# Two transformer layers on one core: the stage between the two expert loops, reordered

## The chip, the cores and the metric

One core of one Trainium2 chip runs the whole program in one launch. The metric is device time in microseconds (us), the median of the runs. "Clock" below is the clock granted to TensorE, as a share of 2.4 GHz; 0.50 is 1.2 GHz.

## The reference, cut to what matters

Batch 2, sequence 1024, 128 channels, all float32: 2048 tokens. Each of four blocks adds to the residual x.

```python
x = x + _L0_attn_ref(_layernorm(x), ...)   # linear attention, convolution, projection
x = x + _L0_ffn_ref(_layernorm(x), ...)    # 8 experts, top 2, hidden 512, gelu
x = x + _L1_attn_ref(_layernorm(x), ...)   # gated linear recurrence
x = x + _L1_ffn_ref(_layernorm(x), ...)    # 8 experts, top 2, hidden 256, gated
...
def _L1_attn_ref(x, Wa, Wx, ba, bx, Lam):
    r = sigmoid(x @ Wa + ba); i = sigmoid(x @ Wx + bx); a = sigmoid(Lam)
    at = a * exp(-r * log(8.0))
    bt = sqrt(1.0 - at * at) * (i * x)
    y[t] = at[t] * y[t-1] + bt[t]          # along the sequence, each batch by itself
...
def _L1_ffn_ref(x, router_scale, router_w, gating_w, linear_w, per_expert_scale):
    logits = (x * rsqrt(mean(x*x) + 1e-6) / sqrt(128) * router_scale) @ router_w
    probs = softmax(logits); renorm = sum of the top-2 probs, or 1 where that is not above 0
    combine = top-2 probs / renorm * per_expert_scale
    out = sum over the top-2 experts of combine * (gelu(x @ g0) * (x @ g1)) @ linear
```

## The kernel before, in words

Tokens stand in 16 tiles of 128 (`TILES`), four groups of four (`GROUPS`), two batches of eight tiles (`BT`) or two groups (`BG`). Every engine has its own instruction list, written out by hand; the engines meet only at semaphores, and an instruction that waits holds up all that stands behind it on its engine. TensorE is PE, VectorE DVE, ScalarE ACT, GpSimd POOL, SyncE SP.

Each layer ends in an expert loop (`pe_ffn`, `dve_ffn`, `act_ffn`, `pool_ffn`, `sp_ffn`). For it each batch is routed: DVE picks the top two experts of every token (`dve_route`), PE counts ranks within the experts (`pe_rank`), DVE makes the row numbers (`dve_slots`) and the weights (`dve_weights`), and ACT and DVE write the normed rows (`row_norm`, `rows_rest`; `act_second` copies them for the second expert). POOL then sends the rows of a batch to HBM, sorted by expert, in 16 indirect DMAs (`pool_scatter`, L305), 32 for both batches, and after these, on the same queue, one for each of the 39 tiles of the loop (`pool_ffn`, L313). `dve_table` works out where each tile lies; the first 9 tiles hold rows of batch 0 alone. SP loads 9 of them once batch 0 is sent, and the rest (`LOTS[2]` on, L253) only when all of batch 1 is sent. At the end of a loop SP loads its results in four loads (L264), one for each group, into `Q` and `K`.

The change lies mostly between the loops, in the recurrence block of layer 1. For each group, before:

- PE adds x, `K` and `Q` by three matmuls with the identity (`residual`, L858 to L860) into bank g; DVE takes the statistics from the bank (`summed`, L1158, L1160), ACT copies the sum back to `X`.
- ACT takes the deviation, DVE scales (`scale`), DVE or ACT norms (`norm_in`), PE turns it (`turned_in`, L872), ACT copies it out to `XNT`, PE makes the two gate products (`gate_products`, L881, L882) and the part of the logits that is known already (`old_in`, L889).
- ACT: two tanh (`gates`, L555, L557), two exponentials (`decay`: L562 for a squared, L565 for a), a square root (`scale_in`, L569).
- DVE: `gated_in` (L1353), a product (L1358) and the scan (L1365) in `recurrence`; PE turns the result back (`scanned`, L901) and makes the rest of the logits (`new_logits`, L914); DVE adds (`added`, L1371) and takes statistics; ACT takes two deviations (`deviation3`), DVE scales (`scale3`).

ACT's functions come in tables; changing from the square root to tanh or exp or back shows as an ACT_TABLE_LOAD, and tiny activations into `WARM` call for one ahead of need. `spin(n)` is n matmuls of ones on PE (L688) that compute nothing. In the trace a matmul and its weight load stand as two records each.

PE's order between the loops:

```python
spin(60, bank[7])
residual(0..3); spin(10, bank[7])
turned_in(0); turned_in(1); gate_products(0); gate_products(1); old_in(0)
turned_in(2); turned_in(3); pe.wait_ge(s["xr"], GROUPS); spin(20, bank[3])
scanned(0); new_logits(0); scanned(1); new_logits(1)
old_in(1); gate_products(2); gate_products(3)
pe.wait_ge(s["xc"], 2); spin(12, bank[3]); pe_rank(pe, 1, 0); spin(30, bank[3])
scanned(2); new_logits(2); scanned(3); new_logits(3)
pe.wait_ge(s["i"], GROUPS); spin(20, bank[6]); pe_rank(pe, 1, 1); spin(30, bank[6])
```

## Time and profile before

| | |
|---|---|
| median of 3 runs | 335.34 us (331.14 to 335.77) |
| the profiled execution | 333.54 us, its span 331.4 us |
| mean clock of TensorE | 0.917 |
| busy share of the span | PE 85%, DVE 54%, POOL 45%, ACT 43% |
| the chain that ended last | PE 45%, POOL 19%, issue 12%, DVE 10%, ACT 6%, DMA 5% |

The span runs from the first to the last instruction; the profiled execution took 2.1 us more than that. On the time axis of the trace layer 0 is routed from 37 to 97 us, its expert loop ends at 161 us, the stage between the loops is at 161 to 245 us, and the second loop runs from there to 317 us, with 14 us behind it for the last loads, sums and stores.

### The profile page before, as it was taken

Reading aid. Unit: us, or ns where it says so; the run is one execution under the profiler, and the core shown is the slowest. Engines: PE = TensorE matmul, PEld = TensorE weight load, DVE = VectorE, ACT = ScalarE, POOL = GpSimd, SP = SyncE. Lnnn points to the kernel's source line nnn. Section 1 sums busy time; section 2 is a strip of 40 time slices with the busy share of each in tenths; the row PEclk is TensorE's granted clock in tenths of the full one; section 3 lists DMA queues with packets and bytes.
Section 4 is the critical chain, followed back from the end, with each engine's and each line's share of the span. In section 5 each row is a group of like instructions: output and inputs, shape, how many; then the busy total and the mean of one; then the engine's idle time right before and its main releaser. Section 6 shows DMA issues by size and latency. Waiting matters only on the chain.

```text
span 331.4 us, 7281 instructions
## 1 busy us (share of the span) xinstructions
PE 282.1 (85%) x2142; PEld 261.5 (79%) x2142; DVE 177.6 (54%) x643; ACT 143.7 (43%) x331; POOL 150.5 (45%) x178
## 2 busy tenths in 40 slices
PE   7789869974999999999999997997859689999800
PEld 7679748973899999999994686697848589999800
DVE  1868985587143434444103549498863436555405
ACT  5363572161344444444301591952504436666500
POOL 4000037707777554554400000037777777777720
PEclk9699969999699999999999998799787979999965
DMA  7899101101524222211070000001126143332137
GB/s 211 161 369 407 63 17 56 51 8 51 146 89 130 82 72 66 67 41 36 1 255 0 0 2 0 2 9 50 56 72 162 60 124 95 86 91 63 39 123 257
DMA packets 29702, 30.42 MB, mean 92 GB/s; under 512 B 4927, under 2 KB 23754, under 8 KB 29666
## 3 DMA queue, kind: packets, MB, share of 16 engines
q1 hardware_dynamic: 24400, 21.16, 22.0%
q0 software_dynamic: 4544, 8.47, 7.3%
q10 hardware_dynamic: 722, 0.34, 0.5%
q8 instruction: 19, 0.31, 0.4%
q14 instruction: 17, 0.14, 0.2%
HBM read 18.31 MB, written 12.55 MB: 93 GB/s over the span
## 4 chain that ended last, share of the span: by engine, by line
PE 45%; POOL 19%; issue 12%; DVE 10%; ACT 6%; DMA 5%; ACTq 1%; SPq 1%; POOLq 0%; DVEq 0%
POOL expert_out L313 11%; PE bank L653 10%; PE bank L663 10%; POOL slots L305 9%; PE bank L688 6%; PE bank L792 2%; DMA BQ<-expert_out 2%; PE bank L725 2%; DMA XS<-slots 1%; PE bank L646 1%; PE bank L775 1%; PE bank L732 1%; PE bank L881 1%; PE bank L738 1%; PE bank L859 1%
## 5 line engine op out<-in xcount | busy, mean ns | idle before, releaser
L305 POOL DMA_INDIRECT slots<-PBF,SL x64 | 65.6, 1026 | 125.3 <-DVE PBF L1039 56.9
L313 POOL DMA_INDIRECT expert_out<-YS,XS x78 | 81.1, 1040 | 40.5 <-DVE YS L1108 25.9
L653 PE MATMUL bank<-XT,WS 128*128 128x128 f32 x624 | 87.8, 286 | 1.5 <-ACT XT L383 1.2
L653 PEld LDWEIGHTS bank<-XT,WS 128*128 128x128 f32 x624 | 80.1, 201 | 3.2 <-DVE WS L1102 2.5
L663 PE MATMUL bank<-W,H 128*128 x468 | 66.0, 278 | 0.6 <-DVE H L1114 0.6
L688 PEld LDWEIGHTS bank<-ONES 128*128 128x128 f32 x496 | 62.1, 207 | 3.5 <-issue 2.5
L688 PE MATMUL bank<-ONES 128*128 128x128 f32 x496 | 63.1, 291 | 1.1 <-POOL QUART L330 1.1
L663 PEld LDWEIGHTS bank<-W,H 128*128 128x128 f32 x468 | 59.6, 195 | 0.9 <-issue 0.8
L1102 DVE COPY WS<-W 128x512 f32 x78 | 34.0, 436 | 32.7 <-issue 29.1
L383 ACT ACTIVATE XT<-bank 128x128 f32<-128x128 f32 x78 | 21.4, 274 | 41.9 <-PE bank L646 41.5
L411 ACT ACTIVATE H<-bank 128x512 f32<-128x512 f32 x39 | 23.3, 597 | 24.9 <-PE bank L653 24.9
L646 PE MATMUL bank<-IDENT,XS 128*128 128x128 f32 x78 | 22.2, 290 | 12.8 <-DMA XS<-slots 12.8
L1108 DVE TENSOR_SCALAR YS<-bank,XS 128x128 f32<-128x128 f32 x39 | 13.7, 351 | 31.5 <-PE bank L663 30.1
L1114 DVE TENSOR_TENSOR H<-bank,G 128x256 f32<-128x256 f32 x39 | 16.5, 424 | 20.4 <-PE bank L663 10.2
L415 ACT ACTIVATE G<-bank 128x256 f32<-128x256 f32 x39 | 15.0, 384 | 20.9 <-PE bank L653 20.2
L646 PEld LDWEIGHTS bank<-IDENT,XS 128*128 128x128 f32 x78 | 11.7, 150 | 13.5 <-issue 8.5
L421 ACT ACTIVATE YS<-bank,XS 128x128 f32<-128x128 f32 x39 | 14.4, 368 | 3.8 <-PE bank L663 1.4
L1158 DVE BATCH_NORM_STATS2 ST<-bank 128x6 f32<-128x128 f32 x16 | 3.6, 283 | 16.9 <-PE bank L860 16.9
L792 PE MATMUL bank<-WKX,O 128*128 128x136 f32 x96 | 11.5, 279 | 0.0
L792 PEld LDWEIGHTS bank<-WKX,O 128*128 128x128 f32 x96 | 11.3, 190 | 0.0
L1158 DVE BATCH_NORM_STATS2 ST<-X 128x6 f32<-128x128 f32 x48 | 10.6, 281 | 0.3
L383 ACT ACTIVATE X<-bank 128x512 f32<-128x512 f32 x4 | 2.4, 600 | 19.1 <-DVE MV L1160 19.1
(226 smaller groups left out, 325.6 us busy)
## 6 DMA issues: line engine op xcount, KB each, us to landing
W<-in_wpack SPq DMA_DIRECT2D x14, 512.0 KB, 10.9
XS<-slots SPq DMA_DIRECT2D x78, 65.0 KB, 2.0
BQ<-expert_out SPq DMA_DIRECT2D x8, 512.0 KB, 6.3
slots<-PAD SPq DMA_DIRECT2D x32, 65.0 KB, 3.9
expert_out<-YS,XS POOLq DMA_INDIRECT x78, 2.4
X<-in_x SPq DMA_DIRECT2D x4, 256.0 KB, 6.5
slots<-PBF,SL POOLq DMA_INDIRECT x64, 2.5
out<-X SPq DMA_DIRECT2D x4, 256.0 KB, 2.9
```

What stands on the lines that cost most here:

```text
L305: nc.gpsimd.indirect_dma_start(slots_d[l][:, :], bass.IndirectOffsetOnAxis(SL[:, l, t, k:k + 1], 0), PB[:, k, t, :], None).then_inc(s[f"sc ...
L313: nc.gpsimd.indirect_dma_start(ys_d[l][:, :], bass.IndirectOffsetOnAxis(XS[a % NXS][:, CH:CH + 1].bitcast(i32), 0), YS[a % NYS][:, :], Non ...
L383: nc.scalar.activation(dst, src, ACT.Copy).then_inc(s[sm], 1)
L411: nc.scalar.activation(H[a % 2][:, :], bank[2 + a % 3][:, :], ACT.Gelu).then_inc(s["gel"], 1)
L415: nc.scalar.activation(G0[a % 2][:, :], bank[2 + a % 3][:, 0:HID1], ACT.Gelu_apprx_tanh).then_inc(s["gel"], 1)
L646: nc.tensor.transpose(bank[a % 2][:, 0:P], XS[a % NXS][:, 0:CH], IDENT[:, :]).then_inc(s["xt_ps"], 1)
L653: last = nc.tensor.matmul(bank[2 + a % 3][:, ks], WS[a % 2][:, ks], XT[a % 2][:, :], start=True, stop=True)
L663: last = nc.tensor.matmul(bank[5 + a % 2][:, 0:CH], H[a % 2][:, k * P:(k + 1) * P], down_w[:, bass.ds(e, 1), k, :], start=(k == 0), stop=( ...
L688: mm(free[:, 0:P], ONES[:, :], ONES[:, :], start=True, stop=True)
L792: last = mm(piece_bank[p][:, i * PX:(i + 1) * PX], O[:, b, at:at + P], WKX[:, k, :], start=(k == 0), stop=(k == 2))
L1102: V.tensor_copy(WS[a % 2][:, :].unsqueeze(1), up_w[:, bass.ds(e, 1), :]).then_inc(s["staged"], 1)
L1114: V.tensor_tensor(H[a % 2][:, 0:HID1], bank[2 + a % 3][:, HID1:2 * HID1], G0[a % 2][:, :], ALU.mult).then_inc(s["gated"], 1)
```

## The change

- **Sum of the residual.** Batch 0 (groups 0 and 1) is now summed by DVE, two additions for each group as its load lands, with its statistics from `X`. PE sums batch 1 (groups 2 and 3) alone. Batch 1 is normed from its banks, and ACT copies it back to `X` later, behind `scale_in`. Banks are dealt out anew to suit.
- **Fillers.** `spin` between the loops: 60, 10, 20, 12, 30, 20 and 30 become 36, none, 16, none, 24, 16 and 44; the one ahead of the first expert loop goes from 20 to 28. PE no longer waits for `xc` ahead of the ranks of batch 0.
- **Decay of batch 0.** ACT makes one exponential in place of two; DVE squares it (`squared`). An exp table is called for ahead of `gates(0)`.
- **Routing of layer 1.** `scale3` moves from ahead of the logits to behind `max_index`. The products with the per-expert scale move from `dve_weights` to `dve_route`, ahead of the scaling that ACT's exponential waits for; the guard against a zero sum becomes one instruction in place of four. `dve_weights` goes ahead of `dve_slots`. ACT norms three rows, takes the exponential, then norms two more. `act_second(1, 0)` goes ahead of `decay(2)`; an exp table is called for before batch 1's rows.
- **POOL** also waits for the normed rows (`rown`, `rowd`) ahead of a batch's first indirect DMA.
- **Layer 0.** `act_second(0, 0)` moves behind `squares_q(2)`.

```diff
@@ -186,9 +186,9 @@
         t3_bank = [bank[4], bank[5], bank[4], bank[5]]
-        r_bank = [bank[6], bank[0], bank[6], bank[0]]
-        i_bank = [bank[7], bank[1], bank[7], bank[1]]
-        yT_bank = [bank[2], bank[3], bank[2], bank[3]]
+        r_bank = [bank[6], bank[0], bank[6], bank[2]]
+        i_bank = [bank[7], bank[1], bank[7], bank[3]]
+        yT_bank = [bank[0], bank[1], bank[0], bank[1]]
@@ -298,6 +298,8 @@
             pool.wait_ge(s[f"row_{l}"], b + 1)
+            pool.wait_ge(s["rown"], BATCH * l + b + 1)
+            pool.wait_ge(s["rowd"], BATCH * l + b + 1)
@@ -478,12 +480,12 @@
-            def row_norm(first, end, ln=1):
+            def row_norm(first, end, ln=1, told=True):
...
                                         bias=NB[:, ln, t:t + 1])
-                    if t + 1 == end:
+                    if told and t + 1 == end:
@@ -516,10 +518,10 @@
             act_exps(act, 0, 0)
-            act_second(act, 0, 0)
...
             squares_q(2)
+            act_second(act, 0, 0)
@@ -535,7 +537,7 @@
             def summed(g):
-                act.wait_ge(s["ag2"], TG * (g + 1))
+                act.wait_ge(s["norm2"], g)
@@ -559,6 +561,9 @@
                 act.wait_ge(s["t3_ps"], g + 1)
+                if g < BG:
+                    a_.activation(Q[:, g], Q[:, g], ACT.Exp, scale=-0.5 * LN8, bias=LB[:, 0:1]).then_inc(s["e"], 1)
+                    return
@@ -576,39 +581,41 @@
                 a_.activation(SD[:, 3, sl], MV[:, 3, sl, 1], ACT.Sqrt, bias=LNE[:, :]).then_inc(s["sd3"], 1)
-            summed(0)
-            summed(1)
...
             turned_in(0)
-            summed(2)
             turned_in(1)
-            summed(3)
             deviation(2, BT, TILES)
+            a_.activation(WARM[:, 6:7], ONES[:, 0:1], ACT.Exp)
...
             decay(1)
-            a_.activation(WARM[:, 6:7], ONES[:, 0:1], ACT.Sqrt)
+            a_.activation(WARM[:, 7:8], ONES[:, 0:1], ACT.Sqrt)
...
             scale_in(1)
+            summed(2)
+            summed(3)
...
             deviation3(0)
-            row_norm(0, 5, 3)
-            a_.activation(WARM[:, 7:8], ONES[:, 0:1], ACT.Exp)
+            a_.activation(WARM[:, 8:9], ONES[:, 0:1], ACT.Exp)
+            row_norm(0, 3, 3, False)
             act_exps(act, 1, 0)
+            row_norm(3, 5, 3)
...
             gates(3)
+            act_second(act, 1, 0)
...
             decay(3)
-            a_.activation(WARM[:, 8:9], ONES[:, 0:1], ACT.Sqrt)
+            a_.activation(WARM[:, 6:7], EPSC[:, :], ACT.Sqrt)
...
             scale_in(3)
-            act_second(act, 1, 0)
             deviation3(1)
-            row_norm(BT, BT + 5, 3)
+            a_.activation(WARM[:, 7:8], EPSC[:, :], ACT.Exp)
+            row_norm(BT, BT + 3, 3, False)
             act_exps(act, 1, 1)
+            row_norm(BT + 3, BT + 5, 3)
@@ -844,14 +851,14 @@
             pe_rank(pe, 0, 1)
-            spin(20, bank[6])
+            spin(28, bank[6])
             pe_ffn(pe, 0)
-            spin(60, bank[7])
+            spin(36, bank[7])
...
-                if g == 0:
+                if g == BG:
@@ -874,10 +881,10 @@
                 pe.wait_ge(s["t3"], g + 1)
-                if g == 1:
-                    pe.wait_ge(s["xr"], 2)
-                elif g >= 2:
-                    pe.wait_ge(s["i"], g - 1)
+                if g == 2:
+                    pe.wait_ge(s["i"], 1)
+                elif g == 3:
+                    pe.wait_ge(s["xr"], BG)
@@ -893,7 +900,7 @@
                 if g < 2:
-                    pe.wait_ge(s["xr"], GROUPS)
+                    pe.wait_ge(s["i"], 2)
@@ -914,9 +921,8 @@
                 last.then_inc(s["new_ps"], 1)
-            for g in range(GROUPS):
-                residual(g)
-            spin(10, bank[7])
+            residual(2)
+            residual(3)
@@ -924,8 +930,8 @@
             turned_in(3)
-            pe.wait_ge(s["xr"], GROUPS)
-            spin(20, bank[3])
+            pe.wait_ge(s["i"], 1)
+            spin(16, bank[7])
@@ -933,22 +939,20 @@
             gate_products(3)
-            pe.wait_ge(s["xc"], 2)
-            spin(12, bank[3])
             pe_rank(pe, 1, 0)
-            spin(30, bank[3])
+            pe.wait_ge(s["i"], GROUPS)
+            spin(24, bank[7])
...
             new_logits(3)
-            pe.wait_ge(s["i"], GROUPS)
-            spin(20, bank[6])
+            spin(16, bank[6])
             pe_rank(pe, 1, 1)
-            spin(30, bank[6])
+            spin(44, bank[6])
...
-        def dve_route(v, l, b, chain):
+        def dve_route(v, l, b, chain, scaled=None):
@@ -967,6 +971,8 @@
                 plain(V.max_index(I8[:, l, t], V8[:, l, t], LG[:, l, t]))
+            if scaled:
+                scaled()
@@ -981,6 +987,11 @@
             link(less)
+            if l == 1:
+                spp = SPS[:, b]
+                link(V.tensor_tensor(spp, OH[:, l, sl],
+                                     PES.unsqueeze(1).unsqueeze(1).to_broadcast(full), ALU.mult))
+                plain(V.tensor_reduce(PR[:, l, sl, 6:8], spp, AX.X, ALU.add))
@@ -1021,21 +1032,13 @@
             if l == 1:
-                link(V.tensor_scalar(pr[:, :, 6:7], pr[:, :, 4:5], 0.0, None, ALU.is_gt))
-                link(V.tensor_tensor(pr[:, :, 4:5], pr[:, :, 4:5], pr[:, :, 6:7], ALU.mult))
-                link(V.tensor_scalar(pr[:, :, 6:7], pr[:, :, 6:7], -1.0, 1.0, ALU.mult, ALU.add))
-                link(V.tensor_tensor(pr[:, :, 4:5], pr[:, :, 4:5], pr[:, :, 6:7], ALU.add))
+                link(V.scalar_tensor_tensor(pr[:, :, 4:5], pr[:, :, 4:5], 0.0, pr[:, :, 4:5], ALU.is_le, ALU.add))
...
                 link(V.tensor_tensor(prob, prob, pr[:, :, 5:6].to_broadcast(two), ALU.mult))
-
-                spp = SPS[:, b]
-                link(V.tensor_tensor(spp, OH[:, l, sl],
-                                     PES.unsqueeze(1).unsqueeze(1).to_broadcast(full), ALU.mult))
-                link(V.tensor_reduce(pr[:, :, 6:8], spp, AX.X, ALU.add))
@@ -1329,14 +1332,22 @@
             def summed(g):
-                v.wait_ge(s["xr_ps"], g + 1)
+                if g < BG:
+                    sl = slice(g * TG, (g + 1) * TG)
+                    q, k = (y[:, g].rearrange("p (t c) -> p t c", t=TG) for y in (Q, K))
+                    v.wait_ge(s[f"yl{g}_0"], 16)
+                    then(V.tensor_tensor(X[:, sl], X[:, sl], k, ALU.add))
+                    then(V.tensor_tensor(X[:, sl], X[:, sl], q, ALU.add))
+                    stats(2, g * TG, (g + 1) * TG)
+                    return
+                v.wait_ge(s["xr_ps"], g - 1)
...
                 v.wait_ge(s["rs2"], g // BG + 1)
-                v.wait_ge(s["xr"], g + 1)
                 for t in range(g * TG, (g + 1) * TG):
-                    ins = V.tensor_scalar(XN[:, t, :], xrow(t), MV[:, 2, t, 0:1], RSTD[:, 2, t:t + 1],
+                    src = xrow(t) if g < BG else bank[g][:, t % TG * P:(t % TG + 1) * P]
+                    ins = V.tensor_scalar(XN[:, t, :], src, MV[:, 2, t, 0:1], RSTD[:, 2, t:t + 1],
@@ -1351,6 +1362,11 @@
                 V.scalar_tensor_tensor(K[:, g], K[:, g], 1.0, XNT[:, g], ALU.add, ALU.mult).then_inc(s["gi"], 1)
+
+            def squared(g):
+                v.wait_ge(s["e"], g + 1)
+                a = Q[:, g].rearrange("p (t c) -> p t c", t=TG)
+                V.tensor_tensor(XN[:, g * TG:(g + 1) * TG], a, a, ALU.mult).then_inc(s["e2"], 1)
@@ -1368,6 +1384,8 @@
                 v.wait_ge(s["yT"], g + 1)
+                if g >= BG:
+                    v.wait_ge(s["xr"], g - 1)
@@ -1401,17 +1419,18 @@
             gated_in(1)
+            squared(0)
+            squared(1)
...
             chain = [0]
-            scale3(0)
             logits(0)
-            dve_route(v, 1, 0, chain)
+            dve_route(v, 1, 0, chain, lambda: scale3(0))
             rows_rest(0, 3)
+            dve_weights(v, 1, 0, chain)
             dve_slots(v, 1, 0, chain)
-            dve_weights(v, 1, 0, chain)
@@ -1420,12 +1439,11 @@
             added(3)
-            scale3(1)
             logits(1)
-            dve_route(v, 1, 1, chain)
+            dve_route(v, 1, 1, chain, lambda: scale3(1))
             rows_rest(1, 3)
+            dve_weights(v, 1, 1, chain)
             dve_slots(v, 1, 1, chain)
-            dve_weights(v, 1, 1, chain)
```

## Rows read from the trace of the kernel before

**Rows 1.** Chain that ended last, 155 to 265 us: start, length, what.

```profile
161.06 13.40 PE bank L688 x120
174.46 0.86 PE bank L858 x2
...
240.89 1.35 POOL slots L305
```

**Rows 2.** Timeline, start of the second loop's later tiles on PE.

```profile
266.10 0.48 PE L646 MATMUL bank<-IDENT,XS 128*128 128x128 f32 x1 [4.07 <-DMA XS<-slots]
```

**Rows 3.** Layer 0 by the timeline: ACT, PE, DVE, POOL, each about batch 1.

```profile
42.71 1.06 ACT L383 ACTIVATE PBF<-PBF 128x1024 f32<-128x1024 f32 x1 [0.58 <-DVE PBF L1272]
...
45.55 2.08 PE L725 MATMUL bank<-WQKV,XNT 128*128 128x128 f32 x8 [3.18 <-ACT XNT L383]
...
53.28 0.69 DVE L1223 TENSOR_TENSOR VR<-bank,VR 128x512 f32<-128x512 f32 x1 [2.02 <-PE bank L738]
...
75.08 0.96 POOL L305 DMA_INDIRECT slots<-PBF,SL  x1 [9.05 <-DVE SL L1003]
```

**Rows 4.** Tile BQ on SP, the first three of four loads: issue, time to landing.

```profile
L264 SPq DMA_DIRECT2D BQ<-expert_out x3: 595/612/623, 164.7 to 166.0; - x3
...
DMA to landing us min/median/max: 4.5/6.5/7.2
```

**Rows 5.** Timeline of DVE: statistics of a group, and the additions at the kernel's end.

```profile
184.80 0.89 DVE L1158 BATCH_NORM_STATS2 ST<-bank 128x6 f32<-128x128 f32 x4 [0.23 <-PE bank L860]
185.72 0.38 DVE L1160 BATCH_NORM_AGGREGATE MV<-ST 128x2 f32<-128x6 f32 x4
...
322.48 0.69 DVE L1133 TENSOR_TENSOR X<-X,BQ 128x512 f32<-128x512 f32 x1 [9.09 <-DMA BQ<-expert_out]
```

**Rows 6.** Windows over a wait of PE and after it: length, busy (instructions) by engine, PEclk.

```profile
77.60:82.30 4.70, 0.00 (x0) 0.00 (x0) 3.42 (x7) 0.00 (x0) 3.79 (x4) 0.94 0.21 60
82.40:88.50 6.10, 5.39 (x23) 4.76 (x24) 0.97 (x3) 1.65 (x5) 4.88 (x5) 0.50 0.64 152
...
199.00:204.50 5.50, 3.70 (x34) 3.61 (x33) 5.36 (x14) 0.89 (x2) 0.00 (x0) 1.00 0.00 0
204.60:211.40 6.80, 6.80 (x15) 3.70 (x16) 5.87 (x46) 4.77 (x12) 0.00 (x0) 0.50 0.00 0
```

**Rows 7.** Timeline of batch 0, from its turning to its first scan.

```profile
186.83 1.04 PE L872 MATMUL bank<-IDENT,XN 128*128 128x128 f32 x8
...
189.73 1.28 ACT L555 ACT_TABLE_LOAD   x1
...
193.68 1.28 DVE L1353 SCALAR_TENSOR_TENSOR BQ<-BQ,XNT 128x512 f32<-128x512 f32 x2
...
196.20 1.28 ACT L592 ACT_TABLE_LOAD   x1
...
199.07 1.23 DVE L1365 TENSOR_TENSOR_SCAN O<-BQ 128x512 f32<-128x512 f32 x1
```

**Rows 8.** Timeline of batch 0's routing, its sending, and ACT's work for batch 1.

```profile
206.55 0.20 DVE L1387 RECIPROCAL RSTD<-SD 128x8 f32<-128x8 f32 x1 [0.56 <-ACT SD L578]
...
206.94 0.22 DVE L1381 TENSOR_TENSOR LG<-bank,LA 128x64 f32<-128x64 f32 x1
...
210.80 0.67 ACT L555 ACTIVATE BQ<-bank,HB 128x512 f32<-128x512 f32 x1
...
215.70 0.23 DVE L1000 TENSOR_TENSOR SP<-bank,EBASE 128x64 f32<-128x64 f32 x1 [4.32 <-PE bank L631]
...
217.36 1.32 ACT L569 ACTIVATE XN<-XN,QUART 128x512 f32<-128x512 f32 x2
...
220.31 1.36 POOL L305 DMA_INDIRECT slots<-PBF,SL  x1 [56.86 <-DVE PBF L1039]
...
221.47 1.23 DVE L1365 TENSOR_TENSOR_SCAN O<-BQ 128x512 f32<-128x512 f32 x1
```

**Rows 9.** Timeline of DVE, batch 1's row numbers.

```profile
235.53 0.29 DVE L1003 TENSOR_REDUCE SL<-SPP 128x16 int32<-128x128 f32 x1
```

## Prediction

> **What bounds the kernel now.** I read the chain that ended last first, and in it the stage between the loops; then the timeline of each engine in that stage, the landings of the loads, and windows of the granted clock. After the first expert loop it runs through 60 fillers of TensorE (13.40 us, 0.2233 each) and then through the identity matmuls of the residual, 12 at 0.86 us, on PE [rows 1]. It goes on through turning, gates, decay, scan and routing to POOL's 32 indirect DMAs. From the first of batch 1, at 240.89, it is POOL until SP may load the later tiles; PE has waited 4.07 us for these when it goes on at 266.10 [rows 1, 2]. From there to the end PE works tile after tile. So a microsecond counts between the loops only if batch 1's rows are sent a microsecond earlier: the 25.2 us from 240.89 to 266.10 and all behind it move as a block. POOL does batch 0's 16 DMAs first, 20.6 us from 220.31 to 240.89 [rows 1, 8], with nothing between, so both batches have to come earlier.
>
> **Layer 0.** Behind `act_exps` ACT now goes straight to `squares_k(2)`; the copy (1.06 us, with 0.58 of waiting ahead of it) comes behind `squares_q(2)`. PE's keys of group 3 stood 3.18 us waiting for ACT's XNT; these come about 1.5 us earlier, and DVE's group 3 product, which stood 2.02 us waiting for PE, with them [rows 3]. PE runs at 0.50 of the clock after that wait, so by when the clock comes back the gain is 1.5 to 2.4 us: DVE's 2.02 and, an estimate, 0.4 that it gets ahead before. A low end of 0 stays, if the fillers in between take the gain. I take **2.0**. POOL doesn't take it back: it is idle 9.05 us ahead of layer 0's batch 1 [rows 3]. The copy is wanted only for POOL's ninth DMA, some 10 us after its first, so moving it costs nothing. The eight more fillers ahead of the loop (1.8 us) end before its first tile, for which PE waits 4.7 us now [rows 6]; without that cover they would cost 1.8. POOL's two new waits are met earlier by DVE and ACT and cost nothing in either layer; behind them on POOL stand only the same DMAs.
>
> **Start of the stage** (all times on the axis of the old trace, as if the first loop ended where it did). The loads of groups 0, 1 and 2 are issued at 164.7, 165.3 and 166.0 and land 4.5, 6.5 and 7.2 us later: 169.2, 171.8, 173.2 [rows 4]. Now the residual starts at 174.46, behind the fillers [rows 1]. After: DVE sums group 0 from 169.2 with two additions of 0.69, statistics of 0.89 and 0.38 [rows 5], together 2.7; it is done at 171.9, and with group 1 at 174.6. Deviation, scaling and norms add some 2, so the input of `turned_in(0)` stands at about 176.6. DVE has nothing to do there today, as no residual stands before 174.46 [rows 1], so its 2.8 us of additions cost no other work anything.
>
> PE is the later one. Its 36 fillers end at 161.06 + 36 x 0.2233 = 169.1, it waits 4.1 us for group 2's load, and then does six matmuls of 0.86 (5.2 us). Before its first tile PE waits 4.7 us with the clock falling at the end of it, and 6.1 us of work follow at 0.50 [rows 6]. A wait of 4.1 us should do the same. At 1.0 throughout the residual ends at 178.4, at 0.50 throughout at 183.5; I take the row's way, 5.5 us low and then high: **180.9**. `turned_in(0)` follows at once, now at 186.83 [rows 7]: 5.9 earlier. Here a rule of the Trainium skill speaks against the cut of the fillers ("TensorE: Matmul & The Clock Gate", section on HAM oscillation): a gap between groups of matmuls, such as a wait for a load, lets the clock fall, and the next group starts cold. The row at 77.6 agrees. But the trace has more than the rule: at 204.6 the clock fell to 0.50 for 6.8 us though PE had no long gap and was busy 3.70 of the 5.50 us before, with transposes and eight-column logits [rows 6]. By the rule alone `gate_products(2)` would stay fast; by the row they start slow. I go by the row.
>
> **To the first scan.** From turning to `gated_in` takes 193.68 - 186.83 = 6.85 [rows 7]; the instructions are the same, so `gated_in` starts at 187.75, two of them take 1.28, and the new `squared` 0.69 like the additions: 189.7. ACT by its side: statistics 1.3 and deviation 0.3 behind the residual, table 1.5, then from gates to the next table 5.2 (the first load ends at 191.01, the next starts at 196.20 [rows 7]) less two exponentials of some 0.7, and 1.5 for that table: 189.2. The two meet; squaring on DVE takes 1.4 from ACT and is there when ACT wants it. ACT makes as many table loads as before; the two copies to `X` (0.6 each) go behind `scale_in`, where ACT waits for DVE's statistics, and are done by 193, some 7 us ahead of `gate_products(3)`, which waits for them. The new banks, SP's list and the told flag change nothing. `scale_in` 0.66, product 0.69: first scan at **191.1**, against 199.07 [rows 7], 7.9 earlier.
>
> **Batch 0's routing.** Before, DVE was free at 205.99 (206.55 less 0.56 of waiting for ACT), did `scale3` in 0.39, then 4.44 us from the logits at 206.94 to the end of its rows (215.70 less 4.32), and then waited 4.32 for the ranks, which PE held behind gate products and fillers [rows 8]. POOL started 4.61 after 215.70. After: the 0.56 is hidden by `max_index`; the scale products add 0.6 ahead of the rows (two like L1003's 0.29 [rows 9]) and leave `dve_weights`, which also loses three small instructions of 0.2. So 0.39 + 4.44 + 0.6 + (4.61 - 1.2) = 8.8 us behind 205.99 - 7.9: POOL starts at **206.9** against 220.31. The ranks have to be there when DVE reaches `dve_slots`, at about 205. PE gets to them past `old_in(1)` and four matmuls of gates: at high clock at 203, at low clock up to 206.6. `dve_weights` ahead of `dve_slots` gives that cover; gone, up to 1.8 of POOL's start is lost, and batch 1 decides anyway.
>
> **Batch 1.** ACT now does exponential, two rows, gates, copy, decay. DVE finishes its own rows at 203.5; I estimate ACT to be through its two at 203.7. From gates to `scale_in` it took 217.36 - 210.80 = 6.56 [rows 8], the copy adds 1.06 [rows 3]: 211.3. Half of 1.32 and a product of 0.69 later comes the scan, at **212.7** against 221.47, 8.8 earlier. DVE, which was late there before, is done with slots and gates at 206.5 and waits. What is late next is ACT. If the gate products come slow, ACT loses up to 0.7. Row numbers ended at 235.82 [rows 9]; less 0.56, plus 0.6, plus weights and POOL's reaction (4.61 less the slots' 0.9, less 1.2: 2.5), less 8.8: POOL starts batch 1 at **229.6** against 240.89. Batch 0 frees it at 206.9 + 20.6 = 227.5. So the sending moves by **11.3**. The slot table comes some 10 earlier, so the early tiles still end ahead of the later ones, of PE's wait of 4.07 [rows 2] some 2.5 stay, and the block moves by 11.3. The 44 fillers ahead of the loop (9.8 us, 11.5 with a slow stretch) end about when its first tile lands.
>
> **Sum.** 2.0 + 11.3 = 13.3 us. The profiled execution took 333.54, its span 331.4 and 2.1 around it: 320.2. The median of the runs lies 1.8 above it, 335.34: **322.0**. Two per cent, what a measurement of this kernel can tell from no change, is 6.7 us: 328.6.
>
> **Rivals.**
> - *The clock holds over the residual, or layer 0 gives all.* The residual then ends at 178.4, 2.5 earlier, and layer 0 gives 0.4 more: 319 or less. Against it stands the wait of 4.1 us. Chance 0.12.
> - *Layer 0's gain is lost in its fillers and the residual runs low throughout*: 2.0 and 2.6 less, 326.6; and some 1.7, an estimate, if more of PE's restart on the later tiles falls into a low stretch like that of [rows 6]: 328.3. Chance 0.13.
> - *The waits only move.* ACT's new order (rows, gates, copy, decay in one queue) keeps batch 1's scan where it was, and batch 0's earlier start merely leaves POOL idle: only layer 0's 2.0 stay, 333. For it: POOL's 32 DMAs go without a break today. Against it: DVE, not ACT, was late for that scan, and all that feeds ACT comes 6 to 13 us earlier. Also here: the reorder doesn't act because the loads decide; but group 0 lands 5.3 us ahead of today's residual. Chance 0.07.
> - *Slower: TensorE at 1.2 GHz over the whole stage*, as the fillers that remain don't bring it up. Residual to 183.5, turning, gates and old logits 5 us more: the first scan at 199, as today. The 16 fillers then take 7.1 and hold up `scanned(0)`; old logits and gates slow put ACT's gates of batch 1 at about 221 and its scan at 228, 6 later than today; the 24 fillers (10.7) hold `scanned(2)` to 233, and batch 1 is sent at about 245, 4 later than now: 339.5. It decides from where the clock stays low past the residual and until `scanned(2)`, some 50 us; two low stretches of 6.8 us are paid above. For it: each low stretch makes PE later. Against it: no row has one longer than 6.8 us. Chance 0.03. By the skill's rule as told above, every wait of PE in this stage would start a low stretch; that is this case, 339.5.
>
> **How the numbers follow.** The forecast has 0.65, by itself 319 to 325. The range goes from 322.0 less 0.4, 2.5 and the 1.8 between median and profiled execution, **317**, to the second rival's 328.3, **328.5**; outside it lie the third and fourth rivals and a little of the first. Faster by over 2%: 0.65 + 0.12 + 0.13 = 0.90; within 2%: 0.07; slower: 0.03.
>
> **What would show it.** Residual of two groups on PE starting near 173 behind a wait of about 4 us, slow at first; DVE's additions at 169 and 172; first scan 16 us ahead of POOL's first DMA; a wait of 2 us of POOL between the batches; an idle DVE of 4 us ahead of batch 1's product with ACT as releaser; layer 0's batch 1 sent 2 us earlier. The prediction is wrong if the ranks come later than 207, if ACT reaches batch 1's gates later than 206, or if the clock stays low past the residual.

## The result, and the profile after

| | before | after |
|---|---|---|
| median, us | 333.24 (4 runs, 331.12 to 335.77) | 316.23 (4 runs, 315.3 to 316.5) |
| profiled execution, span | 333.54, 331.4 | 316.50, 314.5 |
| TensorE's mean clock | 0.917 | 0.916 |

The ratio is 0.9478, 95% interval 0.9427 to 0.9529: faster by 17 us. The forecast was 322.0 (317.0 to 328.5); the time lies 0.8 below the range. Of the 5.8 us between forecast and result, 2.1 come from the median of before, which was 335.34 with three runs. A ratio leaves out executions over 1.5% above the fastest of their kernel (two of the four of loop_spin20, one of the six of rank_between); a median doesn't.

I read both traces from one mark, M: the start of POOL's last result DMA of the first loop (162.46 before, 158.68 after). All before it is layer 0.

**Layer 0.** Timeline of PE, DVE and POOL after the change, where [rows 3] stood:

```profile
43.52 2.08 PE L732 MATMUL bank<-WQKV,XNT 128*128 128x128 f32 x8 [1.54 <-ACT XNT L385]
...
50.24 0.69 DVE L1226 TENSOR_TENSOR VR<-bank,VR 128x512 f32<-128x512 f32 x1
...
72.03 0.96 POOL L307 DMA_INDIRECT slots<-PBF,SL  x1 [6.52 <-DVE SL L1014]
```

PE's wait of 3.18 is 1.54, DVE's of 2.02 is gone, batch 1 is sent 3.05 earlier, the mark 3.78.

**Start of the stage.** Timeline of PE and DVE:

```profile
165.20 0.69 DVE L1339 TENSOR_TENSOR X<-X,BQ 128x512 f32<-128x512 f32 x1 [7.34 <-DMA BQ<-expert_out]
...
169.21 1.65 PE L865 MATMUL bank<-X,IDENT 128*128 128x512 f32 x2 [3.90 <-DMA BQ<-expert_out]
...
173.56 1.02 PE L865 MATMUL bank<-X,IDENT 128*128 128x512 f32 x2
...
176.13 1.04 PE L879 MATMUL bank<-IDENT,XN 128*128 128x128 f32 x8
...
186.38 1.23 DVE L1381 TENSOR_TENSOR_SCAN O<-BQ 128x512 f32<-128x512 f32 x1
```

DVE adds at the landing of group 0; PE waits 3.90 for group 2 and does it slowly; turning is 17.45 behind M (before 24.37, [rows 7]), the first scan 27.70 (before 36.61).

**Routing and sending.** Timeline of DVE, PE and POOL:

```profile
193.22 0.19 DVE L1399 TENSOR_TENSOR LG<-bank,LA 128x64 f32<-128x64 f32 x1
...
197.87 0.40 PE L631 MATMUL bank<-M,NLOWER 128*128 128x64 f32 x2
...
199.96 0.21 DVE L1011 TENSOR_TENSOR SP<-bank,EBASE 128x64 f32<-128x64 f32 x1
...
201.10 1.29 POOL L307 DMA_INDIRECT slots<-PBF,SL  x1 [41.44 <-DVE SL L1014]
...
206.81 0.69 DVE L1374 TENSOR_TENSOR BQ<-BQ,XN 128x512 f32<-128x512 f32 x1 [4.66 <-ACT XN L574]
...
221.83 0.95 POOL L307 DMA_INDIRECT slots<-PBF,SL  x1 [0.30 <-issue]
223.15 0.95 POOL L307 DMA_INDIRECT slots<-PBF,SL  x1 [0.36 <-DVE SL L1014]
...
245.14 1.19 POOL L315 DMA_INDIRECT expert_out<-YS,XS  x1 [0.30 <-issue]
...
248.43 0.48 PE L653 MATMUL bank<-IDENT,XS 128*128 128x128 f32 x1 [4.17 <-DMA XS<-slots]
...
298.43 0.98 POOL L315 DMA_INDIRECT expert_out<-YS,XS  x1 [0.31 <-issue]
```

The ranks are ready before DVE asks for them (before, DVE waited 4.32, [rows 8]). POOL goes from batch 0 to batch 1 with a gap of 0.36, where 0.30 is its gap between any two DMAs, and no gap is longer up to the last result. PE waits 4.17 for its tenth tile, the first of the later ones, as before (4.07, [rows 2]). Between the two profiles batch 0's start moved 19.2 us (220.31 to 201.10), the last result 17.9, the span 16.9.

Here the count of my prediction shows its fault. The rows of before:

```profile
239.63 0.96 POOL L305 DMA_INDIRECT slots<-PBF,SL  x1 [0.30 <-issue]
240.89 1.35 POOL L305 DMA_INDIRECT slots<-PBF,SL  x1 [0.30 <-issue]
242.54 0.96 POOL L305 DMA_INDIRECT slots<-PBF,SL  x1 [0.30 <-issue]
...
262.99 1.12 POOL L313 DMA_INDIRECT expert_out<-YS,XS  x1 [0.30 <-issue]
...
316.32 0.98 POOL L313 DMA_INDIRECT expert_out<-YS,XS  x1 [0.31 <-issue]
```

From 220.31 to 261.72 there are 32 DMAs; the 16th starts at 240.89, so batch 1 begins at 242.54, not at 240.89 as I took from [rows 1]. One batch takes 22.2 us, not 20.6. From the first result to the last it takes 53.33 before and 53.29 after, with no gap of POOL above 0.31 in either. That POOL sets this pace doesn't follow from it (experiment 7).

The 16.9 us, by marks: layer 0 3.78; M to batch 1's first DMA 15.61 (80.08 to 64.47); from there to the end 2.49 *given back* (88.86 to 91.35): 1.54 until the first result, 0.99 behind the last. By PE's tenth tile the 2.49 divide so: 1.72 from batch 1's first DMA to that tile (23.56 before, 25.28 after; 1.37 of it because the sixteen DMAs took longer, 20.55 from the first start to the last in place of 19.18), 0.22 less for PE's thirty later tiles, and the 0.99.

### The profile page after: what moved, and what is told of

Same layout as the page of the kernel before. It is cut to its first block, busy times and chain, and to the rows that moved or that the text cites. A ratio compares the mean times of both kernels' runs of the same rounds, so it can differ in the third digit from the quotient of the medians.

```text
span 314.5 us, 7104 instructions
## 1 busy us (share of the span) xinstructions
PE 267.3 (85%) x2054; PEld 250.4 (80%) x2054; DVE 179.3 (57%) x643; ACT 141.3 (45%) x329; POOL 151.3 (48%) x178
## 3 DMA queue, kind: packets, MB, share of 16 engines
q1 hardware_dynamic: 24400, 21.16, 23.6%
## 4 chain that ended last, share of the span: by engine, by line
PE 38%; POOL 17%; DVE 17%; issue 12%; DMA 8%; ACT 6%; SPq 1%; ACTq 1%; POOLq 0%; DVEq 0%
POOL expert_out L315 12%; PE bank L660 10%; PE bank L670 10%; POOL slots L307 6%; DMA BQ<-expert_out 4%; PE bank L799 3%; DVE ST L1161 2%; PE bank L732 2%; DVE I L973 2%; DMA expert_out<-YS,XS 1%; PE bank L782 1%; PE bank L653 1%; DMA XS<-slots 1%; PE bank L745 1%; PE bank L739 1%
## 5 line engine op out<-in xcount | busy, mean ns | idle before, releaser
L307 POOL DMA_INDIRECT slots<-PBF,SL x64 | 66.5, 1039 | 107.0 <-DVE SL L1014 88.7
L660 PE MATMUL bank<-XT,WS 128*128 128x128 f32 x624 | 85.0, 280 | 1.5 <-ACT XT L385 1.3
L660 PEld LDWEIGHTS bank<-XT,WS 128*128 128x128 f32 x624 | 77.7, 196 | 2.5 <-DVE WS L1105 1.2
L695 PE MATMUL bank<-ONES 128*128 128x128 f32 x420 | 57.5, 305 | 3.5 <-ACT BQ L559 2.4
L695 PEld LDWEIGHTS bank<-ONES 128*128 128x128 f32 x420 | 56.5, 220 | 4.9 <-ACT BQ L559 2.5
L448 ACT ACTIVATE SD<-MV,LNE 128x4 f32<-128x4 f32 (+1 forms) x8 | 2.4, 295 | 23.5 <-DVE MV L1163 23.4
L1161 DVE BATCH_NORM_STATS2 ST<-X 128x6 f32<-128x128 f32 x56 | 12.4, 280 | 0.4
L799 PEld LDWEIGHTS bank<-WKX,O 128*128 128x128 f32 x96 | 11.3, 190 | 0.0
L1136 DVE TENSOR_TENSOR X<-X,BQ 128x512 f32<-128x512 f32 x4 | 2.7, 687 | 10.8 <-DMA BQ<-expert_out 10.8
## 6 DMA issues: line engine op xcount, KB each, us to landing
W<-in_wpack SPq DMA_DIRECT2D x14, 512.0 KB, 11.3
```

The costliest lines, as they stand in the source:

```text
L307: nc.gpsimd.indirect_dma_start(slots_d[l][:, :], bass.IndirectOffsetOnAxis(SL[:, l, t, k:k + 1], 0), PB[:, k, t, :], None).then_inc(s[f"sc ...
L660: last = nc.tensor.matmul(bank[2 + a % 3][:, ks], WS[a % 2][:, ks], XT[a % 2][:, :], start=True, stop=True)
L695: mm(free[:, 0:P], ONES[:, :], ONES[:, :], start=True, stop=True)
L799: last = mm(piece_bank[p][:, i * PX:(i + 1) * PX], O[:, b, at:at + P], WKX[:, k, :], start=(k == 0), stop=(k == 2))
L1161: then(V.bn_stats(ST[:, ln, t], src(t)), t + 1 == end)
```

## The experiments

All numbers in the table but the first column are us behind M, read from each run's trace; the last is from batch 1's first DMA to the end of the span.

| kernel | M | turning | first scan | logits | ranks (PE) | batch 0 sent | batch 1 sent | rest |
|---|---|---|---|---|---|---|---|---|
| before | 162.46 | 24.37 | 36.61 | 44.48 | 52.44 | 57.85 | 80.08 | 88.86 |
| fillers_alone | 161.23 | 19.14 | 31.37 | 39.25 | 47.16 | 52.57 | 74.49 | 89.98 |
| changed | 158.68 | 17.45 | 27.70 | 34.54 | 39.19 | 42.42 | 64.47 | 91.35 |
| after_again | 158.75 | 17.99 | 28.24 | 35.08 | 41.34 | 43.29 | 65.05 | 90.60 |
| pe_sums_all | 157.51 | 17.25 | 27.50 | 34.34 | 38.99 | 42.23 | 64.28 | 91.11 |
| spin54 | 160.22 | 15.93 | 26.18 | 33.02 | 39.28 | 41.22 | 62.99 | 89.69 |
| two_exps | 158.16 | 18.26 | 29.61 | 36.45 | 44.31 | 46.26 | 67.43 | 90.41 |
| routing_undone | 159.01 | 18.42 | 28.67 | 36.54 | 43.46 | 48.86 | 70.35 | 90.74 |
| slots_first | 158.69 | 17.03 | 27.28 | 34.11 | 42.07 | 46.19 | 67.63 | 89.98 |
| copy_late | 158.21 | 17.47 | 27.72 | 34.57 | 42.52 | 44.45 | 65.86 | 90.03 |
| no_fillers | 159.39 | 16.91 | 27.16 | 34.00 | 42.30 | 44.24 | 65.42 | 90.59 |
| rank_between | 160.31 | 15.65 | 25.90 | 32.75 | 36.31 | 40.64 | 62.68 | 89.61 |
| loop_fill | 158.94 | 17.94 | 28.19 | 35.02 | 41.30 | 43.24 | 65.00 | 89.06 |
| best | 159.71 | 15.74 | 26.00 | 32.84 | 36.39 | 40.73 | 62.78 | 89.91 |

The ratios to before have intervals of 0.3 to 0.9% to either side, 1 to 3 us. Of the variants of the changed kernel only routing_undone lies clear of its interval, 0.9427 to 0.9529; where another differs, the total settles nothing, and what is said of it is read from this table, one execution of each, with the spread of the marks in mind.

**1. Layer 0.** copy_alone is the kernel before with one edit (and POOL's two new waits, which belong to it), copy_undone the changed kernel without it, loop_spin20 the changed kernel with the old number of fillers ahead of the first loop.

```diff
             act_exps(act, 0, 0)
-            act_second(act, 0, 0)
             squares_k(2)
             turned(3)
             squares_q(2)
+            act_second(act, 0, 0)
```

> The kernel before with one edit, the copy act_second(0, 0) moved behind squares_q(2) (and POOL's two waits that belong to it). My theory: of the 17 us, layer 0 gave 3.4 to 3.8, and the moved copy alone gives nearly all of it: keys of group 3 start 2.0 to 2.7 us earlier, POOL sends batch 1 some 2.6 to 3 earlier, the loop ends 2.6 to 3.4 earlier, and the total falls by 2.6 to 3.4 us against the kernel before on the same chip. Rival: the gain came from the eight more fillers ahead of the loop or from a lucky clock; then the copy gives 0 to 1.5.

> The changed kernel with act_second(0, 0) put back directly behind act_exps(0, 0), 28 fillers kept. My theory: the loop ends 2.6 to 3.4 us later and the total rises by as much, to 318.9 to 319.6. Rival (fillers or luck): the total rises by 0 to 1.5.

```diff
-            spin(28, bank[6])
+            spin(20, bank[6])
             pe_ffn(pe, 0)
```

> The changed kernel with 20 fillers ahead of the first loop in place of 28. PE then idles some 3.3 us ahead of its first tile in place of 1.46. If the fillers there keep the clock of the first tiles up, those run at 0.50 longer, as in the kernel before (6.8 us in place of 3.4): 0.7 to 1.1 us slower. If they do nothing, the total stays within 0.3.

copy_alone: 332.03 against 334.04, ratio 0.9943 (0.991 to 0.9976), 0.8 to 3.0 us faster. copy_undone: 317.44, 1.2 above the changed kernel's 316.23, within the intervals. The mark stands at 161.23 to 162.46 in the three traces without the moved copy and at 157.5 to 160.3 (median 159.0) in the fourteen with it: 2.3 from median to median. So my theory after the result, 2.6 to 3.4 and more, was too high, read from one pair of profiles; the copy is worth about 2. loop_spin20: 315.77 (ratio 0.9376, 0.932 to 0.9433): no gain of the eight fillers shows.

**2. The fillers behind the first loop**, cut alone in the kernel before.

```diff
-            spin(60, bank[7])
+            spin(36, bank[7])
```

> The kernel before with 36 fillers behind the first loop in place of 60, nothing else. PE's residual of group 0 then starts when its load lands, some 5 us earlier (169.2 for 174.46), waits a little for groups 1 and 2, and runs its first matmuls at 0.50. My theory: the fillers alone are worth 1.5 to 4 us at the end of the residual, and so 1.5 to 4 of the total; the rest of the stage's gain needs DVE's sum of batch 0. Rival: the cut of fillers is most of the gain ahead of the first scan: 5 us or more. Second rival: the slow matmuls behind the wait take it all, 0 or a loss.

328.17 against 334.04, ratio 0.9815 (0.9762 to 0.9869), 4.4 to 8.0 us. Its PE timeline:

```profile
159.66 8.20 PE L688 MATMUL bank<-ONES 128*128 128x128 f32 x72
167.75 1.10 PE L858 MATMUL bank<-X,IDENT 128*128 128x512 f32 x2
```

No wait and no slow matmul: the load of group 0 had landed when the 36 fillers ended. All of the 24 fillers (5.36) had been on the path; turning moves from 24.37 to 19.14. This one number is a third of the whole result; the rival (5 us or more) was right by the median, 5.9.

**3. DVE's sum of batch 0**, undone: PE sums all four groups again.

```diff
-                if g < BG:
...
-                    then(V.tensor_tensor(X[:, sl], X[:, sl], k, ALU.add))
-                    then(V.tensor_tensor(X[:, sl], X[:, sl], q, ALU.add))
...
-                v.wait_ge(s["xr_ps"], g - 1)
+                v.wait_ge(s["xr_ps"], g + 1)
...
-            residual(2)
-            residual(3)
+            for g in range(GROUPS):
+                residual(g)
```

> The changed kernel with DVE's sum of batch 0 undone: PE sums all four groups by identity matmuls, ACT copies groups 0 and 1 back to X, all else as changed, 36 fillers included. With the fillers cut alone, PE ran straight from its fillers into group 0 at full clock with no wait. Theory A: here too; the residual then ends 10.3 us after the fillers, at 175.6 on the changed kernel's axis (176.13 there, where PE waits 3.90 us and then runs slow), so DVE's sum is worth nothing: total within 0.8 us of the changed kernel, either way. Theory B, my prediction's: taking two groups from PE pays; without that the residual ends 1.3 us later at full clock and 3 to 4 later if part of it is slow, and the total rises by 1.3 to 4.

314.48, ratio 0.9464 (0.9407 to 0.9521). PE's timeline, fillers to turning:

```profile
156.84 7.31 PE L701 MATMUL bank<-ONES 128*128 128x128 f32 x64
164.38 1.10 PE L871 MATMUL bank<-X,IDENT 128*128 128x512 f32 x2 [0.24 <-DMA BQ<-expert_out]
...
174.76 1.04 PE L885 MATMUL bank<-IDENT,XN 128*128 128x128 f32 x8
```

Twelve pairs of matmuls behind a wait of 0.24 end 17.25 behind M; six behind a wait, partly slow, end at 17.45 and 17.99. Theory A holds: DVE's sum, the first part of the change, is worth nothing as it stands. PE has to wait for group 2's load, and spends there what DVE takes off it. Where PE stays at full clock, by more fillers (spin54, 15.93) or by luck (rank_between, 15.65), the sum gives 1.3 to 1.6.

**4. More fillers, and none.** spin54 lets the fillers last until that load; no_fillers takes those of the stage away (36, 16, 24 and 16).

```diff
-            spin(36, bank[7])
+            spin(54, bank[7])
```

> The changed kernel with 54 fillers behind the first loop in place of 36, so that they end about when group 2's load lands and PE never waits there. Theory A: the 0.50 of the residual comes from PE's wait of 3.90 us; without the wait it runs at full clock, ends at 174.5 in place of 176.13, and the total falls by 1.2 to 1.7 us. Theory B: the clock falls there all the same; the total stays within 0.5. If load and fillers meet badly, up to 0.5 slower.

> The changed kernel without the 36, 16, 24 and 16 fillers of the stage; the 44 ahead of the second loop stay. Theory A: the residual starts at 0.50 as it does now, and so do turned results, logits and gate products; the ranks of batch 0 come 6.3 to 8 us behind the logits, of which 6.3 are covered by the weights, and batch 1's turning and logits lose up to 1.6: 0 to 4 us slower. Theory B, my prediction's fourth case: TensorE stays at 0.50 over the stage, and the sending comes 15 us later or more. Theory C: the fillers do nothing, within 0.5; or their absence lets something start earlier, a gain.

spin54: 315.37, ratio 0.9488 (0.9428 to 0.9548); no wait, full clock, turning at 15.93, 1.5 to 2.1 earlier than in the two traces of the changed kernel. Theory A, in the trace; the total can't tell 0.9 from 0. no_fillers: 317.42, ratio 0.9512 (0.9449 to 0.9574), 1.2 more, within the intervals. Batch 0's ranks come 8.3 behind the logits, and its sending 10.24 in place of 7.88; nothing like 15 us.

**5. ACT's squaring.**

```diff
-                if g < BG:
-                    a_.activation(Q[:, g], Q[:, g], ACT.Exp, scale=-0.5 * LN8, bias=LB[:, 0:1]).then_inc(s["e"], 1)
-                    return
...
-            squared(0)
-            squared(1)
```

> The changed kernel with the squaring of batch 0 back on ACT (a second exponential for each group, no product on DVE). Theory A: ACT's chain is longer by two exponentials of 0.67 and shorter by a wait of 0.30: the first scan is 1.0 us later, both batches are sent 1.0 later, the total rises by 0.7 to 1.3. Theory B: ACT and DVE meet anyway: nothing, within 0.3.

318.31, ratio 0.956 (0.9476 to 0.9645), 2.1 more, not clear of the changed kernel. From turning to first scan it takes 11.35 in place of 10.25: 1.1, as expected. For the rest there is another cause in the trace: the ranks came late, 7.86 behind the logits, and DVE waited 1.82 for them.

**6. The order of the routing on DVE**: all of it undone, the products and the guard back in `dve_weights` too (routing_undone), then only slots and weights exchanged (slots_first). The first one's edit for batch 0:

```diff
+            scale3(0)
             logits(0)
-            dve_route(v, 1, 0, chain, lambda: scale3(0))
+            dve_route(v, 1, 0, chain)
             rows_rest(0, 3)
-            dve_weights(v, 1, 0, chain)
             dve_slots(v, 1, 0, chain)
+            dve_weights(v, 1, 0, chain)
```

> The changed kernel with DVE's part of the routing as before: scale3 ahead of the logits, the products with the per-expert scale and the four-instruction guard back in dve_weights, slots ahead of weights. Theory A: weights grow from 1.65 to 2.95 us and stand last, DVE waits up to 0.9 for the ranks and up to 0.6 for ACT's deviation, POOL starts 0.5 later behind its last wait; batch 0 is sent 2.1 us later (1.3 to 2.7), batch 1 behind it as much, the total rises by 1.3 to 2.7. Theory B: nearly all of the 6.5 us won between first scan and sending is this order: 4 or more. Theory C: what moved is hidden: 0 to 0.8.

> The changed kernel with dve_slots ahead of dve_weights again, both batches, nothing else. Theory A: DVE stands at the slots from 5.1 us behind its logits and waits for the ranks, which come 5.4 to 7.6 behind them, as the gate products ahead of them on PE run at 1.0 or 0.50; then 0.9 of slots, 1.65 of weights and 0.8 until POOL starts. Batch 0 is sent 8.8 to 11.0 behind its logits in place of 7.9: 0.9 to 3.1 us later, and the total by as much. The rest of the 5 us that the whole order of the routing was worth is then the shorter weights (1.4). Theory B: the order is worth nothing, as both must be done: within 0.4.

routing_undone: 320.91, ratio 0.9627 (0.9557 to 0.9698), 4.7 slower; slots_first: 318.35, ratio 0.9517 (0.9437 to 0.9598), 2.1 more, not clear. DVE's wait for the ranks, in routing_undone and in slots_first:

```profile
203.27 0.22 DVE L1004 TENSOR_TENSOR SP<-bank,EBASE 128x64 f32<-128x64 f32 x1 [3.28 <-PE bank L638]
```

```profile
201.55 0.22 DVE L1011 TENSOR_TENSOR SP<-bank,EBASE 128x64 f32<-128x64 f32 x1 [3.58 <-PE bank L638]
```

From logits to sending it takes 12.32 and 12.08 against 7.88. Not all of that is the order: the ranks came 6.9 and 8.0 behind the logits, where the changed kernel had 4.65, as the gate products ran slow. In two_exps, copy_late and no_fillers, with the new order, ranks 7.86 to 8.30 behind the logits give 9.81 to 10.24. So with late ranks slots ahead of weights cost batch 0 1.8 to 2.3, within theory A's 0.9 to 3.1, because whatever stands behind the slots waits with them; batch 1's first DMA comes 33.52 behind batch 0's logits against 30.98 to 31.42, 2.1 to 2.5 later. The whole order is worth more than the 2.1 I had said: with the 1.94 us that lie between ranks and sending in those three, ranks at 6.92 would give 8.9, an estimate, and routing_undone has 12.32.

**7. What sets batch 1, and the end.** copy_late takes ACT's copy of batch 0's rows out of ACT's way to batch 1's scan; loop_fill holds the clock over PE's wait in the second loop.

```diff
-            act_second(act, 1, 0)
             decay(2)
...
             scale_in(3)
+            act_second(act, 1, 0)
```

> The changed kernel with ACT's copy of batch 0's rows, act_second(1, 0), back behind scale_in(3), off ACT's way to batch 1's scan. Theory A: ACT's chain sets batch 1; scan and sending of batch 1 come 1.06 us earlier, the total falls by about 1.0. Theory B: POOL's 16 DMAs of batch 0 set batch 1; the scan of batch 1 is 1.0 earlier, POOL's gap between the batches stays 0.30 to 0.36, and the total stays within 0.3.

```diff
             def xpose(a):
+                if a == SLOT_TILES + 9:
+                    for _ in range(18):
+                        nc.tensor.matmul(bank[7][:, 0:P], ONES[:, :], ONES[:, :], start=True, stop=True)
```

> The changed kernel with 18 fillers on PE in the second loop, ahead of the turning of its tenth tile (the first later one), where PE waits 4.17 us for the load and then runs 3.4 us at 0.50. Theory A, my prediction's: behind that wait PE sets the end, tile after tile. With the clock held up it is 1.2 to 1.7 us earlier, and so is the total. Theory B, from the trace of the changed kernel: POOL sets the end; from batch 0's first indirect DMA its 71 DMAs follow each other with gaps of 0.3, and from the first result's DMA to the last it takes 53.3 us in both kernels. Then PE's later tiles come earlier and the total stays within 0.4.

copy_late: 315.25, ratio 0.9437 (0.9364 to 0.9511). POOL's gap between the batches is 0.30, the least there is: here batch 0's late start sets batch 1, as DVE had waited 1.91 for the ranks. Batch 1's scan comes 14.45 behind batch 0's logits, against 15.31 and 15.75 in two_exps and no_fillers, whose ranks were as late: about the 1.06 of the copy, which POOL then takes, as theory B has it. In the changed kernel and in ten other traces with the new order the gap is 0.35 to 0.38, and batch 1's first DMA starts 0.27 behind its row numbers: batch 1's own chain was last there, by less than 0.1.

loop_fill: 315.16, ratio 0.9419 (0.9341 to 0.9497). Its PE and POOL, about the tenth tile and at the two ends of the results:

```profile
249.30 0.33 PE L656 MATMUL bank<-IDENT,XS 128*128 128x128 f32 x1 [1.20 <-DMA XS<-slots]
...
245.26 1.00 POOL L315 DMA_INDIRECT expert_out<-YS,XS  x1 [0.30 <-issue]
...
297.95 0.98 POOL L315 DMA_INDIRECT expert_out<-YS,XS  x1 [0.30 <-issue]
```

PE's slow stretch there is gone. From the tenth tile's turning to the end of ACT's row for the last result it takes 46.99 (46.84 in best, with the same fillers), against 48.34 and 49.16 in the two traces of the changed kernel: 1.35 to 2.2 less, where theory A had 1.2 to 1.7. From batch 1's first DMA to the last result it is 74.01 against 75.28 and 74.75; the total doesn't tell the theories apart.

Theory B's reason, POOL's gaps of 0.3, doesn't hold. POOL amid the later tiles in after_again, then in the changed kernel:

```profile
265.22 0.98 POOL L315 DMA_INDIRECT expert_out<-YS,XS  x1 [0.47 <-issue]
266.67 0.98 POOL L315 DMA_INDIRECT expert_out<-YS,XS  x1 [0.47 <-issue]
```

```profile
265.59 1.15 POOL L315 DMA_INDIRECT expert_out<-YS,XS  x1 [0.31 <-issue]
267.04 1.13 POOL L315 DMA_INDIRECT expert_out<-YS,XS  x1 [0.30 <-issue]
```

Both go at 1.45 a tile. In nine of the seventeen traces POOL stands 0.42 to 0.96 ahead of most later results and starts 0.77 behind ACT's row for these: it follows. In the other eight, the two profiles of before and changed among them, its DMAs are longer and start 1.95 behind (best 3.40), at the same pace. And PE, in windows of before and of the changed kernel (columns as in [rows 6]), has no idle time:

```profile
276.00:290.00 14.00, 14.00 (x128) 14.00 (x128) 8.26 (x20) 8.80 (x29) 10.96 (x10) 1.00 0.34 89
```

```profile
276.00:290.00 14.00, 14.00 (x128) 14.00 (x127) 8.10 (x20) 9.03 (x30) 11.18 (x10) 1.00 0.23 70
```

From its tenth tile on PE waits only once in every one of the seventeen traces, 0.6 ahead of the last product. So PE sets the pace of the end; POOL's longer way adds 0.9 behind it (its last DMA starts 1.66 behind ACT's row in place of 0.77).

**8. The ranks, and a better version**, with the changed kernel beside them on one chip.

```diff
             gate_products(2)
+            pe_rank(pe, 1, 0)
             gate_products(3)
-            pe_rank(pe, 1, 0)
```

> The changed kernel again, as the mark for its variants on one chip. 315.3 to 316.5 so far. If the ranks' place behind the gate products is what moves it, its profile here has them 6.3 to 8 us behind the logits in place of 4.65, and batch 0 is sent 0.3 to 2 us later behind them than the 7.88 of before.

> The changed kernel with one line moved: the ranks of batch 0 between the gate products of groups 2 and 3 in place of behind both. Theory A: batch 0's sending waits for ranks that come late in slow stretches; now they come 4.3 to 5.5 us behind the logits, DVE never waits for them, batch 0 is sent 7.9 behind the logits in every run, and the total falls by 0 to 2 us against the changed kernel beside it, some 1.0 in the median; the gate products of group 3 come up to 0.8 later, which POOL's queue hides. Theory B: the ranks were covered anyway; within 0.4.

> The changed kernel with 54 fillers behind the first loop, the ranks between the gate products, and 18 fillers ahead of the tenth tile of the second loop. If the three add up: 1.2 to 1.5 from the residual, 0 to 2 from the ranks, 0.4 from the loop, so 2 to 3.5 us below the changed kernel beside it, about 313. If the gains share one cover (POOL's queue), 1 to 1.5.

after_again 316.16 (ratio 0.9491, 0.9437 to 0.9545), rank_between 315.83 (0.9492, 0.9427 to 0.9556), best 314.38 (0.9453, 0.9404 to 0.9502). The ranks of after_again come 6.26 behind the logits, those of rank_between and best 3.56; from logits to sending it takes 8.21, 7.89 and 7.89. So at 6.26 nearly all is covered, and only runs with ranks at 7.9 or later lose 1.9 or more of batch 0's start; the total of rank_between shows no gain. best lies 1.8 below the changed kernel beside it, with batch 1 sent 2.3 earlier in the trace; the two intervals overlap, so that it is faster is likely and not settled.

## Why the prediction was off

**What bounds the kernel.** That both batches must come earlier, and that POOL's 32 DMAs go without a pause, was right, and so was "from there to the end PE works tile after tile": from the tenth tile on no trace has a wait of PE but the one ahead of the last product. One reading was wrong, batch 1's first DMA (one row too early). And the block didn't only move: what stands behind that DMA took 2.49 longer after the change.

**Layer 0, 2.0.** Right: 0.8 to 3.0 by copy_alone, 2.3 by the marks. The 3.78 between the two profiles was chance: with the moved copy the marks alone spread by 2.8.

**Start of the stage, residual to 180.9.** A wait of 3.90 (I had 4.1) and slow matmuls behind it: right as a mechanism. In M's terms 18.44 was said, 17.45 and 17.99 came: the slow stretch was 3.4 and 5.2 us, not 5.5 (with which my own sum gives 181.15, not 180.9). What I didn't see is what the gain is made of. Of 24.37 - 17.45 = 6.92, the cut fillers gave 5.23 and the ten behind the residual 2.2; DVE's sum gave back about 0.5 by the wait it exposes.

**First scan, 191.1** (28.64 behind M): 27.70, the 1.0 of the step ahead. The squaring is worth 1.1; I had 1.4 taken from ACT.

**Batch 0's routing, POOL at 206.9** (44.44): 42.42 and 43.29. I had taken 0.8 from DVE's last instruction to POOL and it was 0.28. That ranks would come between 203 and 206.6 and cost up to 1.8 where the cover ends was right: they start 201.7 to 206.8 on that axis in the variants, with losses of 0 to 2.4. "Batch 1 decides anyway" holds, but by less than 0.1, in eleven of the twelve traces with the new order; in copy_late batch 0's late start cost batch 1 1.2, through POOL.

**Batch 1, 229.6**: its chain was right in kind (DVE idle 4.66 with ACT as releaser, I said 4), forecast 1.4 too late at the scan. From that scan to batch 1's first DMA it took 15.6, where I had 16.9, and the row numbers ended at 64.2 behind M. The wait of 2 us of POOL was 0.36: with 22.2 us for a batch in place of 20.6, batch 0 frees POOL at 229.1 by my own sum, just ahead of 229.6. That the two chains are level I did not see.

**The step that failed is the sum's second term, "the sending moves by 11.3".** It moved 15.6: 1.65 of the 4.3 is the miscounted row (229.6 lies 12.9 ahead of 242.54), 1.0 the residual, 1.7 routing and ACT's chain (1.3 of it behind batch 1's scan). With 1.8 more from layer 0 than I took and 2.5 given back behind batch 1's first DMA, which I had at 0, the profiled span fell by 3.6 more than forecast; the other 2.1 of the miss is the median of before. The 1.8 and the 2.1 are chance of the executions, not mechanism.

**Rivals.** The first (clock holds or layer 0 gives all, 319 or less) came nearest in the number, not in its reason: in both traces of the changed kernel the clock fell over the residual. The second (328.3) and the third (waits only move, 333) are out by the result; so is the fourth (1.2 GHz over the stage), and no_fillers, 317.42 without 92 of the stage's fillers, shows that their lack doesn't bring it about.

What stays open: why the rest from batch 1's first DMA to the end differs, 88.9 to 91.4 us, between executions. Its parts do: 23.6 to 25.4 to the tenth tile, 46.8 to 50.4 for PE's later tiles, 14.8 to 16.1 behind the last result's DMA.

## What to carry to other kernels

Undo a change part by part: the part that is named first may carry nothing, and a number in a loop of fillers a third. Before a chain is priced, count the rows of a repeated instruction. A queue without a gap needn't set the pace: look for a trace in which it stands waiting, and for the engine that never does. Put work that needs nothing ahead of a wait whose end varies: here that saved some 2 us of batch 0's start in runs with late ranks; that it costs nothing in the others was argued, not run.

## What the runs showed of the hardware

**The clock behind the same wait.** PE's first pair of the residual in after_again, in rank_between (same 36 fillers) and in no_fillers, by the timeline:

```profile
168.88 2.05 PE L865 MATMUL bank<-X,IDENT 128*128 128x512 f32 x2 [3.49 <-DMA BQ<-expert_out]
```

```profile
170.74 1.10 PE L865 MATMUL bank<-X,IDENT 128*128 128x512 f32 x2 [3.79 <-DMA BQ<-expert_out]
```

```profile
169.29 2.05 PE L864 MATMUL bank<-X,IDENT 128*128 128x512 f32 x2 [11.30 <-DMA BQ<-expert_out]
```

After 3.49 us the matmuls ran slow for 5.2 us, after 3.79 not at all, after 11.30 for 3.5. Ten traces have this wait behind 36 fillers, of 3.29 to 4.20 us: from the first pair to the turning it takes 6.92 to 8.02 us in nine of them, partly at 0.50, and 5.22 at full clock in rank_between. The Trainium skill ("TensorE: Matmul & The Clock Gate", section on HAM oscillation) has the next group start cold behind each such wait. Nine of the ten agree, and no_fillers; rank_between doesn't. A forecast of one such wait carries this spread, 2.8 us.

**Slow without a wait.** From the eight-column logits into the gate products the clock is at 0.50 though PE has no idle time. In the 3 us before the fall (188 to 191) PE was busy 2.29, with transposes and matmuls of eight columns. Windows of after_again, columns as in [rows 6]:

```profile
191.75:195.25 3.50, 3.50 (x18) 3.50 (x17) 3.36 (x30) 1.28 (x3) 0.00 (x0) 0.50 0.00 0
```

**POOL's DMAs beside DVE's scans.** Most indirect DMAs of a batch take 0.95 to 0.96 on POOL. In the changed kernel two take longer, while DVE does batch 1's products and scans (206.81 to 210.66):

```profile
207.74 1.79 POOL L307 DMA_INDIRECT slots<-PBF,SL  x1 [0.30 <-issue]
209.84 1.60 POOL L307 DMA_INDIRECT slots<-PBF,SL  x1 [0.30 <-issue]
211.74 0.96 POOL L307 DMA_INDIRECT slots<-PBF,SL  x1 [0.30 <-issue]
```

Before, the second and the third took 1.49 and 1.59 beside them. In all seventeen traces, whatever POOL had done until then, the DMA under way when batch 1's last scan ends is over 0.77 to 0.78 us later, and the next starts 1.07 to 1.08 behind the scan: POOL's beat follows DVE's scan. That is why the two chains are level in eleven traces: nine DMAs of 1.26 after that next one POOL is free for batch 1, 12.45 behind the scan, and batch 1's row numbers let it start at 12.5. The Trainium skill ("SBUF — State Buffer", the warning on DVE blocking DMA) says that a DMA issued from POOL's queue stalls while a DVE instruction holds the pair of ports that the two share. The rows agree in time; that these products and scans hold that pair, no run here shows.
